# Last group's columns on ScalarE in two passes, in place of one compare on VectorE

### What is the reference?

```python
dense_out = jnp.maximum(dense_x @ w1 + b1, 0.0) @ w2 + b2              # 13 -> 8 -> 64
emb = jax.vmap(lambda t, idx: t[idx], in_axes=(0, 1), out_axes=1)(tables, sparse_x)
interaction = jnp.concatenate([emb.reshape(B, -1), dense_out], axis=1)  # 2048 x 1728
logits = jnp.maximum(interaction @ tw1 + tb1, 0.0) @ tw2 + tb2         # 1728 -> 16 -> 1
return jax.nn.sigmoid(logits)
```

### Which lines change?

ScalarE first replaces `e_bc` in place by its distance to the partition's number, |e_bc + part_j1|, where `part_j1` now holds the negative of what it held. In the following step ScalarE makes `last_columns` as relu(1 - distance). The pair stands in steps 6 and 7 of each table, in steps 8 and 9 of the first. VectorE's compare, formerly at step 6 (11 in the first table), is gone. There are two new semaphores.

```diff
+            def distances_of_ends(s):
+                act.wait_ge(ends_loaded, fill(HALVES * (s + 1)))
+                if s == 0:
+                    act.wait_ge(part_ready, 1)
+                act.activation(e_bc[:, :], e_bc[:, :], ACT.Abs, bias=part_j1[:, 0:1]).then_inc(ends_apart, 1)
+
+            def make_last_columns(s):
+
+                act.wait_ge(ends_apart, s + 1)
+                if s:
+                    act.wait_ge(bank_done, s * GROUPS * BANKS)
+                act.activation(last_columns[:, :], e_bc[:, :], ACT.Relu, bias=1.0, scale=-1.0)\
+                   .then_inc(last_columns_ready, 1)
...
+                s, g = divmod(j, GROUPS)
+                if g == (LAST_COLUMNS_STEP if s else WHOLE - 4):
+                    distances_of_ends(s)
+                if g == (LAST_COLUMNS_STEP if s else WHOLE - 4) + 1:
+                    make_last_columns(s)
                 if j == DENSE_STEP + 3:
                     act.wait_ge(bottom_in_psum, 1)
...
-            dve.tensor_scalar(part_j1[:, :], part_f[:, 4:5], 1.0, None, ALU.add)
+            dve.tensor_scalar(part_j1[:, :], part_f[:, 4:5], -1.0, -1.0, ALU.mult, ALU.add).then_inc(part_ready, 1)
...
-            def make_last_columns(s):
-                dve.wait_ge(ends_loaded, fill(HALVES * (s + 1)))
-                if s:
-                    dve.wait_ge(bank_done, s * GROUPS * BANKS)
-                dve.tensor_scalar(last_columns[:, :], e_bc[:, :], part_j1[:, 0:1], None, ALU.is_equal)\
-                   .then_inc(last_columns_ready, 1)
...
-                if g == (LAST_COLUMNS_STEP if s else WHOLE - 1):
-                    make_last_columns(s)
```

More of the change, by code:

```diff
@@ L220, in embedding_mlp_kernel @@
         key_ready = sem("key_ready")
+        part_ready = sem("part_ready")
+        ends_apart = sem("ends_apart")
         last_columns_ready = sem("last_columns_ready")
```

### What does the profiler show before the change?

The page is one execution under the profiler, slowest core; times in us unless marked ns, Lnnn a source line. Parts: engine busy times, 40 slices in busy tenths (PEclk is TensorE's granted clock), DMA queues, the critical chain, the costliest instruction groups (busy, mean ns, idle before and its releaser), DMA issues.

```text
span 368.9 us, 6175 instructions
## 1 busy us (share of the span) xinstructions
PE 355.4 (96%) x2166; PEld 309.6 (84%) x2166; DVE 266.9 (72%) x648; ACT 247.1 (67%) x245; POOL 272.0 (74%) x286
## 2 busy tenths in 40 slices
PE   1899999999999999999999999999999999999996
PEld 1687788888888888888888888888888888888895
DVE  8767467677877687768876877688668867886481
ACT  1869667875977587757875777578757875787300
POOL 6777777777777777777777777777777777777750
PEclk9999999999999999999999999999999999999985
DMA  8899999828942894389527962797369633232320
GB/s 209 61 283 297 250 167 296 226 27 222 324 80 25 212 329 85 24 178 328 119 28 161 320 143 27 149 295 182 28 137 328 159 56 26 26 28 28 25 22 3
DMA packets 60330, 54.51 MB, mean 148 GB/s; under 512 B 20236, under 2 KB 54924, under 8 KB 59276
## 3 DMA queue, kind: packets, MB, share of 16 engines
q1 hardware_dynamic: 48828, 45.03, 42.1%
q0 software_dynamic: 8704, 8.93, 23.4%
q10 hardware_dynamic: 2768, 0.16, 0.5%
HBM read 53.94 MB, written 0.16 MB: 147 GB/s over the span
## 4 chain that ended last, share of the span: by engine, by line
PE 90%; SPq 4%; DMA 2%; ACT 1%; DVE 1%; issue 1%; ACTq 0%
PE looked_ps L775 53%; PE projected_ps L758 25%; PE hidden_ps L798 6%; PE last_ps L798 3%; DMA table_end<-in_L_rec_tables 2%; PE looked_ps L787 2%; SPq L262 1%; PE hidden_ps L833 1%; ACT onehot L399 1%; SPq L312 1%; SPq L310 0%; DVE tableT L577 0%; PE last_ps L833 0%; SPq L270 0%; SPq L313 0%
## 5 line engine op out<-in xcount | busy, mean ns | idle before, releaser
L378 POOL DMA_INDIRECT emb<-in_L_rec_tables,row_index x272 | 268.7, 988 | 83.8 <-issue 82.6
L399 ACT ACTIVATE onehot<-key,bias 128x2048 fp32r<-128x2048 f16 (+1 forms) x111 | 216.8, 1956 | 44.0 <-PE looked_ps L775 44.0
L775 PE MATMUL looked_ps<-onehot,parts 128*128 128x512 f32 x864 | 226.6, 404 | 0.0
L775 PEld LDWEIGHTS looked_ps<-onehot,parts 128*128 128x128 f32 x864 | 155.2, 190 | 28.9 <-DVE picked_sum L613 0.9
L758 PEld LDWEIGHTS projected_ps<-w_bd,tableT 128*128 128x128 f32 (+1 forms) x936 | 117.3, 188 | 17.8 <-issue 10.7
L758 PE MATMUL projected_ps<-w_bd,tableT 128*128 128x64 f32 (+1 forms) x936 | 117.3, 269 | 8.7 <-DVE tableT L577 8.2
L577 DVE STREAM_TRANSPOSE tableT<-table 128x512 f32<-128x512 f32 x108 | 76.0, 704 | 2.2 <-DMA table_end<-in_L_rec_tables 1.8
L582 DVE COPY own<-projected_ps 128x128 f32<-128x128 f32 x108 | 29.8, 276 | 44.9 <-PE projected_ps L758 44.7
L426 ACT ACTIVATE parts<-diff 128x128 fp32r<-128x128 f32 x99 | 29.4, 297 | 30.3 <-DVE diff L587 17.7
L602 DVE TENSOR_TENSOR parts<-diff,parts 128x128 fp32r<-128x128 f32 x99 | 28.7, 290 | 19.5 <-ACT parts L426 16.8
L587 DVE TENSOR_TENSOR diff<-own 128x128 f32<-128x128 f32 x99 | 28.9, 292 | 3.1
(11 more groups left out here) (99 smaller groups left out, 77.0 us busy)
## 6 DMA issues: line engine op xcount, KB each, us to landing
table<-in_L_rec_tables SPq DMA_DIRECT2D x8, 3072.0 KB
row_bc<-digits_dram SPq DMA_DIRECT2D x8, 1024.0 KB, 5.0
h_bc<-digits_dram SPq DMA_DIRECT2D x9, 512.0 KB, 8.8
emb<-in_L_rec_tables,row_index POOLq DMA_INDIRECT x272, 4.7
e_bc<-digits_dram SPq DMA_DIRECT2D x18, 128.0 KB, 6.5
table<-in_L_rec_tables SPq DMA_DIRECT2D x1, 1536.0 KB
table<-in_L_rec_tables SPq DMA_DIRECT2D x1, 1024.0 KB, 7.5
table<-in_L_rec_tables SPq DMA_DIRECT2D x1, 512.0 KB, 4.2
```

The source lines that it names most:

```text
L378: pool.indirect_dma_start(out=emb[:, tg % BUFFERS, f, t4 * D:(t4 + 1) * D], out_offset=None, in_=rows_v, in_offset=bass.IndirectOffsetOnAx ...
L399: act.activation(onehot[:, j % SLOTS, cols], key[:, s % 2, cols], ACT.Sigmoid, bias=bias[:, g:g + 1], scale=STEEP).then_inc(made, 1)
L775: last = pe.matmul(looked_ps[q][:, :], parts[:, j % SLOTS, part, :], onehot[:, j % SLOTS, q * BANK:(q + 1) * BANK], start=g == 0 and part ...
```

### How fast was the old version?

| | before |
|---|---|
| median of 3 runs | 371.52 us (370.63 to 371.59) |
| the profiled execution | 370.71 us, span 368.9 us |
| TensorE (PE) busy | 355.4 us, 96% |
| VectorE (DVE) busy | 266.9 us, 72% |
| ScalarE (ACT) busy | 247.1 us, 67%, 245 instructions |
| GpSimd (POOL) busy | 272.0 us, 74% |
| mean granted TensorE clock | 0.984 |

### Did it help?

New time over old: 1.0072, so slower.

| | before | after |
|---|---|---|
| median | 371.55 us (370.63 to 371.86, 4 executions) | 374.06 us (373.55 to 374.63, 4 executions) |
| the profiled execution | 370.71 us, span 368.9 us | 374.63 us, span 372.8 us |
| VectorE busy | 266.9 us | 260.5 us |
| ScalarE busy | 247.1 us | 263.1 us |
| mean granted TensorE clock | 0.984 | 0.984 |

The ratio is 1.0072, with a 95% interval of 1.0048 to 1.0096: 2.5 us slower, where 0.1 us was forecast. These are four executions on each side.

The account below looks back on a forecast made before the run. TensorE, busy 96% of the span, was taken to bound the kernel. 371.52 us plus 0 for tables 1 to 8 and 0.0 to 0.2 for the first gave about 371.6 us, range 370.7 to 372.9.

Parts of the forecast that it names:

- Nothing is gained by relieving VectorE: Nine compares of 0.748 us, 6.7 us in all, leave VectorE, which does not set the end.
- The later tables cost nothing: Tables 1 to 8: ScalarE passes of about 1.0 us fit its 44.0 us idle time or the lead; 0 us.
- The first table loses at most 0.2 us: First table: distance pass ahead of the bottom layer's activation, which ends at about 46.3; its TensorE reader started at 46.34.
- The strongest way to slower: First table: e_bc lands only after 8.4 us, at 46.2; TensorE waits 1.5 us, time 373.0 us; slower 0.17.

Follow-up runs that it names:

- the reverse kernel: The change with only the first table's columns made by two ScalarE passes, tables 1 to 8 compared on VectorE; 374.34 us, ratio 1.0050 to the kernel before.

### Why the prediction missed

The prediction was 371.6 us, between 370.7 and 372.9: nothing lost in eight of the nine tables, at most 0.2 us in the first. Measured first were 374.06 us against 371.55, ratio 1.0072; the same change timed again in twelve executions gave 372.24 against 372.12, ratio 1.0005 (0.9973 to 1.0036).

**The main cause.** As far as the one pair of profiles shows, most of the first 2.5 us is where transfers landed, and a smaller part is one wait that the change makes. In that pair, 3.9 us apart, some 3.3 us were lost behind a table transfer and behind row_bc, the 1 MB of digit rows that VectorE needs in step 7 of the first table; no instruction of the change releases either wait. The remaining 0.65 us is the change's own: in step 8 of the first table the distance pass of 1.13 us stands in ScalarE's queue ahead of the bottom layer's activation, and TensorE waits for that activation's result, bottomT.

That this wait comes from the pass is shown. One such pass put into the kernel before, alone, makes the same wait (0.57 us). With the keys that need row_bc made a step later, so that VectorE no longer holds the others up, the change waits 0.93 us for bottomT and its median is 1.1 us above that of the kernel before with the same later keys, and 1.1 us above the change with the activation put ahead of the distances, which has no such wait. The profiles show the wait; the times, with 95% of the two differences between 0.0 and 2.9 and between -0.3 and 2.5 us, do not quite clear their noise. In two of the four profiles that have this wait, TensorE's clock fell right behind it, to a granted 0.62 and 0.67 over 4 us. It is not in every execution: a second profile of the change, in which row_bc held TensorE up for 2.10 us and its clock then was at half, has none.

That the kernel before loses time to the same transfers is seen in its spread: it ran between 368.9 and 378.3 us in 87 executions, and between 369.70 and 372.40 in twelve once VectorE no longer waited for row_bc in step 7. Why all four first executions of the change lay above 373.5 us, as 13 of those 87 and four of the change's later twelve did, stays open.

**Nothing is gained by relieving VectorE.** Right. VectorE's busy time fell by 6.4 us (266.9 to 260.5), and nothing of that reached the end.

**The later tables cost nothing.** Right. The two traces are 3.92 us apart at the first table's last look-up and 3.96 us at the last chunk. The passes took 1.13 and 1.04 us each, where 1.0 was estimated, 19.6 us in all against 18, and ScalarE's idle time before its one-hot passes fell from 44.0 to 32.0 us. With all eighteen passes kept and the first table's moved two steps later, the kernel had a ratio of 0.9976 (0.9948 to 1.0004). Against this stands a ratio of 1.0035 (1.0009 to 1.0061) with the first table's compare put back on VectorE and the sixteen later passes kept. Its profile lost 1.4 us over tables 1 to 8, but so did that of the reverse kernel, which has none of the sixteen; what made this drift is not known. The Trainium skill, page "ScalarE: Activation LUTs", section "What ACT_TABLE_LOAD costs", prices an activation at 280 ns plus 0.833 ns a column with a bias read from memory, and at 186 ns plus the same with constants alone. By these figures 1133 and 1039 ns is the estimate here. The trace agrees, with 1132 and 1043 ns. The section "Table sets: the hidden batching unit" of the same page says that the absolute value and relu are in every table set, and by that no reload is due. The trace agrees: it has one table load in all, of 1.28 us, at the start.

**The first table loses at most 0.2 us.** This step failed: its term of 0 to 0.2 us measured 0.65 us in the change's first profile, and 0.93 us where nothing else held TensorE up. It took the slack of the bottom layer's activation, 46.34 - 45.21 = 1.1 us, from the one profile at hand. (With 1.0 us in front the activation ends at 46.2, not at the 46.3 of the prediction; the slip changes nothing.) There VectorE's first key, which waits for row_bc, began at 42.53. In the seven other profiles with this order it began at 43.31, 43.62, 44.29, 45.23, 45.25, 45.46 and 46.45: the profile of before was the luckiest of eight. When row_bc lands later, TensorE and ScalarE are both held up by VectorE and start again together. ScalarE's activation then begins 0.88 us behind TensorE's look-up (46.32 against 45.44, in the kernel with the first table's compare back on VectorE) instead of 0.2 us. Of the 1.1 us of slack 0.47 us is left there, and 0.46 us in the kernel with the first table's passes two steps later. The distance pass takes 1.04 us from its start to that of the activation: it uses up the 0.47 us, and some 0.6 us more are TensorE's wait.

**The strongest way to slower** was e_bc landing late, for 1.5 us. In the first profile it was not that: the distance pass started without waiting for e_bc, and the cost came from its place in the queue. With VectorE's own wait for row_bc taken away it did occur, as 2.65 us of waiting for e_bc on ScalarE and 0.93 us on TensorE.

**The range** had no room for the spread of the kernel itself. The base of the sum was a median of three executions within 1 us of each other; 29 executions of the same kernel spanned 8.9 us. That a repeat gave 372.24 us, inside the range, does not make the step right: the spread of the executions is wider than the wait that it mis-sized.

### What carries over to other kernels?

An engine with 30% of its time idle can take more work for free, but not at every place of its queue: look which instruction stands behind the new one, who waits for it, and put the new work after it. Slack that is read just behind a wait for a transfer holds for that one landing only; work out what is left of it when the transfer comes a few microseconds later and both engines start together. And where a kernel's start hangs on loads whose landing varies, four executions can lie together and still be off by more than the effect that is sought: here 1.0072 became 1.0005.

### What did the runs show of the hardware?

One and the same transfer can land 3 us later from one profile to the next: row_bc, 1 MB, issued at 36.82 and 37.67 with the same transfers issued ahead of it, was there after 5.7 us in the kernel before and after 8.8 us in the change. Already four early weight loads held up SyncE's queue for 4.33 to 6.02 us from one profile to another, from the same start at 3.15 us.

A short wait of an otherwise busy TensorE can cost more than itself. Behind waits of 0.67, 0.93, 2.03 and 2.10 us the granted clock went down from its upper level (2.4 GHz) to its lower (1.2 GHz), to 0.50 over 4 us in the two longest, and eight matmuls took up to 3.78 us instead of 2.09. It did not behind waits of 0.78 and 1.21 us, nor behind 0.81 and 0.57 us in one profile, nor behind 1.48 and 0.65 us in another, in both with a look-up of 2.1 us between the two. The Trainium skill, page "TensorE: Matmul & The Clock Gate", section "Part 1: The HAM clock gate", says that the hardware judges activity in windows that run freely, not in step with the kernel. The runs agree in so far as the length of the wait alone did not decide.
